# Causal masks of an attention kernel: GpSimd affine selects on the exponentials in place of identity matmuls on the scores

**Trace summary.** How to read it: one execution, slowest core, us unless ns; L and a number is a source line. 1 busy time by engine, 2 the same in 40 slices (tenths; PEclk the granted TensorE clock), 3 DMA queues, 4 the chain that set the end, 5 groups by cost and what they waited for, 6 DMA issues and landing times. The chain is left out here.

```text
span 944.3 us, 18212 instructions
## 1 busy us (share of the span) xinstructions
PE 686.2 (73%) x6284; PEld 488.0 (52%) x6285; DVE 541.8 (57%) x1384; ACT 381.7 (40%) x664; POOL 310.7 (33%) x407
## 2 busy tenths in 40 slices
PE   2699999937999999505777623888888864179980
PEld 2588777725777676403444312555556534047650
DVE  4777776526787864583333231788888746702113
ACT  2266556413555565202333301266665542023320
POOL 2323111022332210423767622222332001376772
PEclk9999999966999999556999965599999995569996
DMA  6800000000000000050111242000000000521115
GB/s 201 247 7 8 6 0 1 2 0 1 2 2 1 0 2 2 0 90 23 47 46 46 41 133 68 7 7 7 7 0 1 1 1 5 88 53 38 47 50 147
DMA packets 40339, 33.89 MB, mean 36 GB/s; under 512 B 4712, under 2 KB 34747, under 8 KB 40277
## 3 DMA queue, kind: packets, MB, share of 16 engines
q1 hardware_dynamic: 35156, 23.56, 9.9%
q0 software_dynamic: 5120, 9.50, 4.3%
HBM read 21.47 MB, written 12.62 MB: 36 GB/s over the span
## 5 line engine op out<-in xcount | busy, mean ns | idle before, releaser
L989 DVE TENSOR_REDUCE row_max<-W 128x4 f32<-128x512 f32 (+1 forms) x320 | 205.4, 684 | 74.0 <-PE W L1482 55.0
L767 ACT ACTIVATE PT<-ST 128x768 f32<-128x768 f32 (+1 forms) x192 | 161.9, 879 | 83.6 <-PE ST L1514 57.3
L1479 PE MATMUL W<-KS,QS 96*128 96x256 bf16 (+1 forms) x768 | 134.7, 270 | 24.3 <-DVE KS L981 8.3
L1479 PEld LDWEIGHTS W<-KS,QS 96*128 96x128 bf16 x768 | 73.1, 102 | 64.3 <-issue 15.7
L1510 PE MATMUL ST<-QS,KS 128*128 128x256 bf16 x384 | 101.7, 277 | 2.6 <-DVE QS L1008 2.1
L1533 PE MATMUL OT<-PT,VA 128*32 128x256 f32 (+1 forms) x1536 | 89.1, 350 | 1.0 <-ACT PT L767 1.0
L1482 PE MATMUL W<-const_b 128*128 128x128 bf16 x512 | 84.9, 227 | 0.0
L551 POOL TENSOR_TENSOR qk_s<-qk_s,qk_t 128x256 f32<-128x256 f32 (+1 forms) x16 | 15.9, 994 | 187.8 <-DVE qk_t L954 187.8
L1461 PE MATMUL W<-const_b,parts 128*96 128x128 bf16 x640 | 58.0, 239 | 12.9 <-POOL parts L571 9.0
L535 POOL TENSOR_TENSOR rstd<-var_eps,half_neg 128x2 f32<-128x2 f32 x24 | 16.9, 704 | 139.6 <-DVE var_eps L916 139.6
L757 ACT ACTIVATE KS<-W,hmask 96x1024 bf16<-96x1024 bf16 (+1 forms) x64 | 53.0, 891 | 20.5 <-PE W L1461 20.2
(11 more groups left out here) (247 smaller groups left out, 1410.1 us busy)
## 6 DMA issues: line engine op xcount, KB each, us to landing
token_rows<-rows SPq DMA_DIRECT2D x4, 1032.0 KB, 11.5
w_sb<-block_out SPq DMA_DIRECT2D x16, 256.0 KB, 4.2
ctx<-in_ctx SPq DMA_DIRECT2D x16, 128.0 KB, 2.2
w_sb<-in_L_ffn_w SPq DMA_DIRECT2D x2, 1024.0 KB, 7.1
cf_sb<-in_L_ffn_c_fc SPq DMA_DIRECT2D x1, 2048.0 KB, 15.2
block_out<-zero_row SPq DMA_DIRECT2D x1, 2048.0 KB, 9.1
out<-X SPq DMA_DIRECT2D x4, 256.0 KB, 2.9
const_f<-const_c SPq DMA_DIRECT2D x1, 672.5 KB, 8.1
```

The source lines that it names most:

```text
L767: act.activation(PT[p % 4][:, :, 0:L.cols], ST[p % 2][:, :, 0:L.cols], ACT.Exp, scale=L.scale).then_inc(s["exp"], 1)
L989: dve.tensor_reduce(row_max[:, i, h:h + k], bank[:, 0:k * t].rearrange("p (h t) -> p h t", t=t), AX.X, ALU.max).then_inc(s["w_dve"], 1)
L1479: last = pe.matmul(bank[:, j * t:(j + 1) * t], QS[m.par][0:MROW, h // L.per_group, i * P:(i + 1) * P], KS[m.par][0:MROW, h, 0:t], start=Tr ...
```

**Old kernel.**

| what | value |
|---|---|
| time, median of 3 runs | 945.11 us (941.88 to 945.52) |
| the profiled execution, its own time | 946.09 us |
| its span in the profile | 944.3 us |
| PE (TensorE matmul) busy | 686.2 us, 73% |
| PEld (TensorE weight load) busy | 488.0 us, 52% |
| DVE (VectorE) busy | 541.8 us, 57% |
| ACT (ScalarE) busy | 381.7 us, 40% |
| POOL (GpSimd) busy | 310.7 us, 33% |

**Task.**

```python
# a0: token s sees only the tokens before it; token 0 sees itself
mask = jnp.triu(jnp.ones((Sq, Sq), dtype=bool), k=0).at[0, 0].set(False)
scores = jnp.where(mask, -jnp.inf, scores)
probs = jax.nn.softmax(scores, axis=-1)
out = jnp.einsum('bhst,bhtd->bhsd', probs, vh)
...
# f0: token s sees the tokens up to itself
causal = jnp.tril(jnp.ones((s, s), bool))
scores = jnp.where(causal, scores, -jnp.inf)
attn = jax.nn.softmax(scores, axis=-1)
```

**Change tried.** The two identity matmuls that masked each head's transposed scores in a0 and f0 go. Scores that belong to masked places now pass through the exponential, which gets a constant bias of -50 in these two layers; GpSimd then writes zeros into the masked places of the two diagonal blocks of each head in `PT`, both heads of a pair in one instruction (in a0 two instructions, the second for the first query column). `values` waits for GpSimd's semaphore `masked` instead of ScalarE's `exp`. On GpSimd the masks of a batch are laid between the pieces of the split. The masks of the maxima stay as they were. A semaphore for the setup is merged with another.

```diff
-            def split(f):
+            def split_rest(f):
...
+            def mask(b, p):
+                pool.wait_ge(s["exp"], b.of(8, p + 1))
+                pool.sem_inc(stands["pool"], 1)
+                diagonal = PT[p % 4][:].rearrange("p u (c t) -> p u c t", t=S)
+                if L.name == "a0":
+                    pool.affine_select(diagonal[:, :, :, 1:P], diagonal[:, :, :, 1:P], [[0, 2], [0, TPB], [1, P - 1]],
+                                       ALU.is_gt, 0.0, base=1, channel_multiplier=-1)
+                    last = pool.affine_select(diagonal[:, :, :, 0:1], diagonal[:, :, :, 0:1], [[0, 2], [-1, TPB], [0, 1]],
+                                              ALU.is_ge, 0.0, base=0, channel_multiplier=-1)
+                else:
+                    last = pool.affine_select(diagonal[:, :, :, 0:P], diagonal[:, :, :, 0:P], [[0, 2], [0, TPB], [1, P]],
+                                              ALU.is_ge, 0.0, base=0, channel_multiplier=-1)
+                last.then_inc(masked, 1)
...
             def step(at):
                 if at.f and L.rope:
                     rotate(at.f)
                 if at.g and not L.late:
                     deviations(at.g)
+                masks_of(at.b, 0, 2)
                 if at.f:
-                    split(at.f)
+                    split_rest(at.f)
+                masks_of(at.b, 2, 4)
+                if at.f:
+                    split_copies(at.f)
+                masks_of(at.b, 4, 8)
+                if at.f:
+                    split_low(at.f)
...
                 act.activation(PT[p % 4][:, :, 0:L.cols], ST[p % 2][:, :, 0:L.cols], ACT.Exp,
-                               scale=L.scale).then_inc(s["exp"], 1)
+                               bias=exp_shift[:] if L.causal else 0.0, scale=L.scale).then_inc(s["exp"], 1)
...
-                    last = pe.matmul(bank[:, 0:S], KS[b.par][:, h, 0:P], rhs, start=True, stop=not L.causal)
+                    last = pe.matmul(bank[:, 0:S], KS[b.par][:, h, 0:P], rhs, start=True, stop=True)
                     if L.causal:
-                        pe.matmul(bank[:, 0:P], ident_b, masks[:, 3 + mask_of(L, 0), :], start=False, stop=True)
-                        pe.matmul(bank[:, S:S + P], KS[b.par][:, h, P:S], rhs[:, P:S], start=True, stop=False)
-                        last = pe.matmul(bank[:, S:S + P], ident_b, masks[:, 3 + mask_of(L, 1), :],
-                                         start=False, stop=True)
+                        last = pe.matmul(bank[:, S:S + P], KS[b.par][:, h, P:S], rhs[:, P:S], start=True, stop=True)
...
             def values(b, q):
-                pe.wait_ge(s["exp"], b.of(8, 2 * q + 2))
+                if L.causal:
+                    pe.wait_ge(masked, Batch(b.half + (B // 2 if L.rope else 0), b.par).of(8, 2 * q + 2))
+                else:
+                    pe.wait_ge(s["exp"], b.of(8, 2 * q + 2))
```

More of the change, by code:

```diff
@@ L33 @@
 NEG = -1e30
+SHIFT = -50.0
 PARTS = 3
@@ L262, in program @@
         hmask = sb("hmask", [P, 6])
+        exp_shift = sb("exp_shift", [P, 1])
         rope_t = sb("rope_t", [P, 48])
@@ L374, in program @@
         stands = {n: sem(f"stands_{n}") for n in ("pe", "dve", "pool", "sp")}
-        pool_ready = sem("pool_ready")
+        masked = sem("masked")
         zeroed = sem("zeroed")
@@ L558, in split @@
                 pool.sem_inc(stands["pool"], 1)
-                at = lambda k: f.of(SPLIT_STEPS, k)
                 for a in range(2):
@@ L562, in split, with split_copies @@
                                        ALU.subtract).then_inc(s["split"], 1)
-                pool.wait_ge(s["split"], at(2))
+            def split_copies(f):
+                slots = slots_of(L, f)
+                pool.wait_ge(s["split"], f.of(SPLIT_STEPS, 2))
                 pool.sem_inc(stands["pool"], 1)
@@ L567, in split, with split_low @@
                 pool.tensor_copy(slots[:, 1, :, 1:5:3, :], bcast(sv(rest, 1), 2, 2)).then_inc(s["split"], 1)
-                pool.wait_ge(s["split"], at(4))
+            def split_low(f):
+                slots = slots_of(L, f)
+                pool.wait_ge(s["split"], f.of(SPLIT_STEPS, 4))
                 for a, low, mid in ((0, 5, 3), (1, 2, 1)):
@@ L572, in split, with masks_of @@
                                        ALU.subtract).then_inc(s["split"], 1)
+            def mask(b, p):
[11 more added lines that the diff above has]
+                last.then_inc(masked, 1)
+            def masks_of(b, lo, hi):
+                if b and L.causal:
+                    for p in range(lo, hi):
+                        mask(b, p)
             def step(at):
@@ L670, in _ @@
         def _(pool):
[L671 to L674, removed]
+            pool.memset(exp_shift[:], SHIFT).then_inc(zeroed, 1)
+            pool.memset(half_neg[:], -0.5).then_inc(zeroed, 1)
+            pool.memset(eps_t[:], EPS).then_inc(zeroed, 1)
+            pool.memset(zero_row[:], 0.0).then_inc(zeroed, 1)
+            pool.memset(ones_b[:], 1.0).then_inc(zeroed, 1)
             for T in VA:
@@ L677, in _ @@
             pool.memset(m_tok[:], 0.0).then_inc(zeroed, 1)
-            pool.wait_ge(pool_ready, 4)
-            pool.wait_ge(zeroed, 3)
+            pool.wait_ge(zeroed, 8)
             for T in VA:
@@ L881, in _ @@
                     .then_inc(wT_copied, 1)
-            act.wait_ge(zeroed, 7)
+            act.wait_ge(zeroed, 12)
             for L in LAYERS:
@@ L1355, in _ @@
             dve.wait_ge(consts_cast, 5)
-            dve.wait_ge(zeroed, 7)
+            dve.wait_ge(zeroed, 12)
             dve.wait_ge(loaded["x"], 16)
@@ L1798, in _ @@
             pe.wait_ge(wT_copied, 2)
-            pe.wait_ge(zeroed, 7)
-            pe.wait_ge(pool_ready, 4)
+            pe.wait_ge(zeroed, 12)
             for n, L in enumerate(LAYERS):
```

**Predicted.** It took TensorE to bound both causal layers. Gains of 0.85 us a batch in f0 and 0.3 us in a0, eight batches each, made 9 us, less about 1 us: 937 us, 8 chances in 10 between 922 and 962.

**Effect.** About level: a run takes 0.43% less time than it did.

The changed kernel takes 940.66 us (937.29 to 944.36), the kernel before, run beside it, 944.33 us (941.84 to 946.46). The ratio is 0.9957, with a 95% interval of 0.9946 to 0.9967: faster by 0.43%, about 4 us.

What follows compares the result with a forecast made beforehand.

Steps and rivals of the forecast that it cites:

- the likeliest case: Whole kernel: faster by over 0.5%, chance 0.62.
- the case within 0.5%: Whole kernel: time within 0.5% of the kernel before, chance 0.13.
- TensorE as the limit: Both causal layers: TensorE sets the pace; 32 fewer matmuls save 1.8 us a batch, at most 28 us from 16 batches.
- The price of a mask: GpSimd, between exponential and `values`: 0.75 us in f0, 1.05 us in a0, estimated from a cast and a two-input operation.
- the feared affine select of twice a cast's price: GpSimd: select about 1.5 us, `values` 2 us late every batch, near 965 us; slower by over 0.5% had 0.25.
- filling and emptying: Batches that fill and empty the two pipelines cannot hide masks and give back about 1 us.
- The end of a batch: Last exponentials some 0.8 us earlier; last `values` then start 0.4 us earlier in f0, 0.15 us later in a0.
- The first half of a batch: Earlier half of each batch saves 0.9 us of matmuls, half counted because of VectorE's load and masks before the split.
- The sum: Gains of 0.85 us a batch in f0 and 0.3 us in a0, 9 us less about 1 us: 8 us, 937 us.

**Why the prediction landed near, and which of its steps missed.**

The forecast was 937 us, faster by 8 us, between 922 and 962 us. Measured were 940.66 us, faster by 0.43% or about 4 us: the direction and the range hold, half of the gain is missing, and the likeliest case, faster by over 0.5%, did not come; the case within 0.5%, given 0.13, did.

**Main cause.** The identity matmuls were worth 20 us, and the masks' new place between exponential and `values` gives most of that back as waits of TensorE. Without the affine selects the kernel took 925.9 us (0.978 of before). With the affine selects executed on a buffer that nobody reads, and the split of queries and keys finished ahead of a batch's last four masks, it took 927.0 us (0.981): GpSimd's load as such costs 1 to 3 us, which the intervals do not tell from nothing. The same order of work with `values` waiting for the masks took 941.2 us (0.997). So the dependence alone costs 14 to 15 us in 16 batches. The trace shows it where it arises: 15.2 us of TensorE's waits before `values` end with a mask.

**TensorE as the limit, 1.8 us of matmuls a batch.** The forecast took TensorE to set the pace in both causal layers, with a ceiling of 28 us; 20 us were there. In the first layer the step held: with the affine selects gone, a batch takes 17.9 us instead of 19.4, so 1.5 of the 1.8 us come through. In the second layer it held in part: a batch at full granted clock takes 18.2 us instead of 19.3, so 1.1 us come through. There TensorE runs into waits for ScalarE's copies of the keys, 0.58 to 0.74 us a batch; up to the end of the second layer they sum to 7.0 us without affine selects, and to 3.0 us before the change.

**The price of a mask.** Estimated were 0.75 us in the second causal layer and 1.05 us in the first; measured were 0.64 us, and 0.80 us from one mask's start to the next (0.65 and 0.20 us, overlapping a little). Both estimates were too high, the second by a quarter of a microsecond, and the feared affine select of twice a cast's price did not come: the cast of 512 elements took 0.60 us in the same trace. (By the forecast's own terms, 2 us lost in each of 16 batches against half of 0.9 us saved, and 1 us for filling and emptying, that case ends near 971 us and not 965.)

**The end of a batch.** The forecast had the last exponentials 0.8 us earlier, by all the matmuls that left the second half of the batch. A batch's 16 heads go in 8 pairs, 0 to 7, with an exponential and a mask each; the second half starts with the scores of pair 4. From there to the end of exponential 7 both layers took 4.94 us before and 4.45 us after, so 0.49 us: the matmuls of pair 7 are not ahead of exponential 6, which alone came 0.66 to 0.67 us earlier, and 0.18 us went to the bias, which the forecast did not count. Each exponential takes 899 ns with the bias and 809 without. In the second layer the step from the last exponential to `values` was forecast at 0.85 us and measured 0.86, so the end of a batch gained 0.14 us instead of 0.4. In the first layer that step measured 1.03 us where the forecast's own times make 1.4. This error and the one in the exponentials nearly cancel, by luck: the end of a batch lost 0.03 us there instead of 0.15.

The Trainium skill's page "ScalarE: Activation LUTs", in the section "What ACT_TABLE_LOAD costs", says that each per-partition pointer operand, a bias in a tensor being one, adds about 93 ns to an activation. The traces agree: 899 - 809 = 90 ns.

**The first half of a batch.** Half of the 0.9 us saved there was to survive, 0.45 us in either layer. This is the largest miss. By the scores of pair 4, over four steady batches at a granted clock of 1.00 before and after, the mean gain was 0.17 us in the first layer and 0.06 us in the second, where single batches ranged from 0.25 us gained to 0.23 us lost. In the first layer 0.6 us had been gained at this point without affine selects; after the change TensorE waited 0.27 to 0.46 us for pair 1's mask ahead of the first `values`. In the second layer, with the masks on the unread buffer and the early split, only 0.2 us had been gained, behind the wait for the keys; after the change, two of the four batches waited 0.27 and 0.48 us more for pair 1's mask. The forecast had given VectorE's load and the split as its reasons to halve the saving, and neither ScalarE's copies of the keys nor pair 1's mask.

**The sum.** So two terms were mis-sized: the first half in both layers, and the end of a batch in the second. Per batch the second causal layer gained 0.21 us instead of the forecast 0.85, and the first one 0.14 instead of 0.3. Eight of each are 2.8 us, and the work behind these layers starts 388.24 - 385.48 = 2.8 us earlier in the profiled executions, so the 1 us that the forecast took off for filling and emptying the pipelines does not show. The rest of the measured 4 us lies in parts that the change doesn't touch; single executions of the kernel before differ by more than that, and its origin stays open.

**Two paths through the last masks.** One leads to `values`. The other comes from the order of GpSimd's program: the split's low parts stand behind the masks, and with them the next batch's transposes. With `values` freed of the masks but the split still behind them, the kernel took 935.9 us, and TensorE waited 0.84 us at the head of a batch for the split. In the changed kernel moving the split ahead changed nothing (941.2 against 940.7 us), since it lay in the shadow of the first path. Here, taking away one of the two paths showed less than its price, and moving the hidden one showed none.

**What to carry to other kernels.**

Work that moves from a full engine to one with time to spare is free only if nobody waits for it: count the latency that it adds to the chain from its producer to its consumer, against the slack that lay there before (here 0.51 us against 0.86 to 1.03 us), and not the idle share of the engine that takes it. Count also what the relieved engine will wait for next: in the second causal layer 1.8 us of matmuls less bought 1.1 us, even without a mask in the way. A small cost can be free until its place comes to end a stage: a bias of 90 ns per exponential was free on the kernel before (945.5 against 945.5 us), and moving it into an operation elsewhere gave 2.7 us on the changed one. When an added piece is put into an engine's program, see what now stands behind it.

**What the runs showed of the hardware that was not expected.**

The exponentials of 128x768 elements took 90 ns more each with a bias in a tensor than with the constant 0.0 (899 against 809 ns, 128 of each).

A VectorE operation with both inputs in SBUF stretched beside GpSimd's work: the subtraction that forms the remainders of the maxima took 192 ns in the mean before and 278 after. In five batches of a0 it took 0.60 to 0.61 us; in each of them it started while GpSimd executed the last operations of the split. The maxima themselves, read from PSUM, stayed at 684 ns:

```profile
L1025 DVE TENSOR_REDUCE row_max<-W 128x4 f32<-128x512 f32 (+1 forms) x320 | 205.1, 684 | 66.2 <-PE W L1518 47.3
...
L1034 DVE TENSOR_TENSOR max_hi<-row_max,m_tok 128x32 f32<-128x32 f32 x24 | 6.7, 278 | 0.8
```

The Trainium skill's page "GPSIMD Engine Reference", section "1. Specifications", says that GpSimd shares its SBUF interfaces with VectorE and names VectorE's instructions with two SBUF inputs as one kind that contends. The trace agrees with that for this operation, 278 against 192 ns. It was not on the path of the changed kernel: with the split finished ahead of the last four masks the operation took 192 ns again, and the kernel 941.2 us.
